# A vision block on one core: a weight's low part on GpSimd, an earlier rounding, and an embedding on both column halves

## The diff under test

It does three things. VectorE's `low_win_a` goes; GpSimd makes the same low part in two halves, after the bias's low part and ahead of its copy of the first expert weights. ScalarE rounds and keeps the first tile between the two casts of the projection weights instead of after both, and VectorE's `cut(0, 0)` moves from behind `low_win_b` to the place of `low_win_a`. The last tile (64 tokens) is embedded with even terms in rows 0 to 63 of its bank and odd terms in rows 64 to 127, and VectorE adds the two halves with one more addition.

```diff
@@ GpSimd
             pool.wait_ge(bias_lo, 1)
+            pool.wait_ge(win_hi, 1)
+            for c in (slice(0, 2 * D), slice(2 * D, 4 * D)):
+                g.tensor_tensor(win_l[:, c], win_s[:, 0, c], win_h[:, 0, c].bitcast(f32), ALU.subtract).then_inc(win_lo, 1)
             pool.wait_ge(ld_w1[0], 16)
             pool.wait_ge(xn_ready[0], 6)
             g.tensor_copy(w1_h[:, :, :W1P], piece1(0)).then_inc(w1_first, 1)
@@ ScalarE
             cut_high(win_h[:, 0, :], win_s[:, 0, :], win_hi)
+            cut_tile(0, 0, tr_done, 2)
+            keep(0, 2)
             deviation(2)
             cut_high(win_h[:, 1, :], win_s[:, 1, :], win_hi)
-            cut_tile(0, 0, tr_done, 2)
-            keep(0, 2)
             cut_tile(0, 1, tr_done, 3)
@@ VectorE
             def embed(t):
                 rows = TT[t][1]
                 dve.wait_ge(tok_done, t + 1)
-                v.tensor_tensor(h_s[:rows, t, :], bank[t % 2][:rows, :D], tokb_s[:rows, :], ALU.add).then_inc(h_ready, 1)
+                op = v.tensor_tensor(h_s[:rows, t, :], bank[t % 2][:rows, :D], tokb_s[:rows, :], ALU.add)
+                if stacks(t):
+                    op.then_inc(h_half, 1)
+                    dve.wait_ge(h_half, 1)
+                    op = v.tensor_tensor(h_s[:rows, t, :], bank[t % 2][rows:2 * rows, :D], h_s[:rows, t, :], ALU.add)
+                op.then_inc(h_ready, 1)
                 stats(0, (t,), h_s)
...
-            def low_win_a():
-                dve.wait_ge(win_hi, 1)
-                v.tensor_tensor(win_l[:, :], win_s[:, 0, :], win_h[:, 0, :].bitcast(f32), ALU.subtract).then_inc(win_lo, 1)
...
             embed(2)
-            low_win_a()
+            cut(0, 0)
             normalise(2)
             embed(3)
             low_win_b()
-            cut(0, 0)
             cut(0, 1)
@@ TensorE, embed(t)
-                    last = mm(bank[t % 2][:n, :D], x_s[:, KP * s + k * n:KP * s + (k + 1) * n], tokw_s[:, k, :],
-                              start=k == 0, stop=k == KP - 1)
+                    parts = 2 if stacks(t) else 1
+                    row = n * (k % parts)
+                    last = mm(bank[t % 2][row:row + n, :D], x_s[:, KP * s + k * n:KP * s + (k + 1) * n], tokw_s[:, k, :],
+                              start=k < parts, stop=k >= KP - parts)
@@ TensorE, project(0) and the first gate
-                    pe.wait_ge(win_lo, 2)
+                    pe.wait_ge(win_lo, 3)
```

More of the change, by code:

```diff
@@ L239, in build @@
             sem, ["b2_blank", "sel_blank", "ghl_blank", "second_blank", "folded"])
-        eps_set, lg_set, spec_ev, h_ready, h2_ready, ones_set = map(
-            sem, ["eps_set", "lg_set", "spec_ev", "h_ready", "h2_ready", "ones_set"])
+        eps_set, lg_set, spec_ev, h_half, h_ready, h2_ready, ones_set = map(
+            sem, ["eps_set", "lg_set", "spec_ev", "h_half", "h_ready", "h2_ready", "ones_set"])
         xt_ready, nb_ready = sem("xt_ready"), sem("nb_ready")
```

## The computation

```python
h = x_patches @ W.T + b                        # 576 x 768 -> 576 x 192
n = (h - mean(h)) / sqrt(var(h) + 1e-5)        # layer norm over 192 features
proj = n @ w_in + b_in                         # 192 -> 4 * 192
x_proj, z_proj, v1, v2 = split(proj, 4)
conv = depthwise_conv1d(x_proj, filt)          # long filter made from 64 basis functions
h = h + (conv * v1 * v2 * silu(z_proj) + x_short) @ w_out + b_out
h = h + moe(layernorm(h))                      # 8 experts, top 2, hidden size 288, exact gelu
```

## Baseline

| What | Value |
|---|---|
| time, median of 3 runs | 103.14 us (101.86 to 103.46) |
| the profiled execution's own time | 102.28 us |
| its span in the profile | 100.5 us |
| TensorE matmul busy | 95.6 us (95%) |
| TensorE weight load busy | 89.0 us (89%) |
| VectorE busy | 76.8 us (76%) |
| ScalarE busy | 61.6 us (61%) |
| GpSimd busy | 62.1 us (62%) |
| chain that ended last: TensorE / VectorE | 77% / 15% |
| granted TensorE clock | 1.0 of full speed |

### One profiled run, no edit

How to read it: one execution, slowest core, us unless ns; L and a number is a source line. 1 busy time by engine, 2 the same in 40 slices (tenths; PEclk the granted TensorE clock), 3 DMA queues, 4 the chain that set the end, 5 groups by cost and what they waited for, 6 DMA issues and landing times.

```text
span 100.5 us, 2155 instructions
## 1 busy us (share of the span) xinstructions
PE 95.6 (95%) x714; PEld 89.0 (89%) x714; DVE 76.8 (76%) x220; ACT 61.6 (61%) x144; POOL 62.1 (62%) x92
## 2 busy tenths in 40 slices
PE   5999999999999999999999999999999999999980
PEld 2399986999998898988999999999998999999970
DVE  3006899989989937999997957999975687788890
ACT  0531489789897897983889965346556444667000
POOL 7943017475959769899369664198775377649000
PEclk9999999999999999999999999999999999999999
DMA  2999999992000000000000000000020000000003
GB/s 26 385 404 417 313 365 397 393 387 82 0 0 3 7 0 0 0 3 7 0 0 0 0 0 7 3 0 0 0 78 0 7 0 3 0 0 0 0 7 98
DMA packets 4275, 8.52 MB, mean 85 GB/s; under 512 B 506, under 2 KB 1960, under 8 KB 4264
## 3 DMA queue, kind: packets, MB, share of 16 engines
q1 hardware_dynamic: 3654, 7.48, 20.8%
q10 hardware_dynamic: 578, 0.89, 2.4%
q0 software_dynamic: 32, 0.02, 0.1%
HBM read 7.94 MB, written 0.44 MB: 83 GB/s over the span
## 4 chain that ended last, share of the span: by engine, by line
PE 77%; DVE 15%; issue 3%; ACT 2%; DVEq 0%
PE bank L1054 31%; PE bank L1261 6%; PE bank L1268 5%; PE bank L1267 5%; PE bank L1266 5%; PE bank L1153 4%; PE bank L1060 4%; PE bank L1078 3%; PE bank L1264 3%; DVE x_s L788 2%; DVE st L713 2%; PE bank L1273 1%; DVE xtl L750 1%; DVE h_s L725 1%; PE bank L1272 1%
## 5 line engine op out<-in xcount | busy, mean ns | idle before, releaser
L662 ACT ACTIVATE x_s<-bank,pk 128x256 f32<-128x256 f32 (+1 forms) x36 | 17.9, 497 | 17.8 <-PE bank L1054 17.7
L502 POOL TENSOR_TENSOR gmhl<-x_s,gmhl 128x256 fp32r<-128x256 f32 (+1 forms) x36 | 19.1, 558 | 10.8 <-ACT gmhl L676 10.8
L932 DVE SCALAR_TENSOR_TENSOR h_both<-bank,gt,h_both 128x192 f32<-128x192 f32 (+2 forms) x47 | 21.1, 472 | 5.5 <-PE bank L1275 2.7
L1054 PE MATMUL bank<-xth,w_h 128*128 128x256 f32 (+1 forms) x72 | 21.8, 309 | 0.1
L1054 PE MATMUL bank<-xtl,w_h 128*128 128x256 f32 (+1 forms) x72 | 20.1, 295 | 0.0
L676 ACT ACTIVATE gmhl<-x_s 128x256 fp32r<-128x256 f32 (+1 forms) x36 | 15.6, 437 | 0.5 <-PE bank L1268 0.5
L1054 PEld LDWEIGHTS bank<-xth,w_h 128*128 128x128 f32 x72 | 13.6, 188 | 0.9 <-ACT x_s L662 0.5
L1054 PEld LDWEIGHTS bank<-xtl,w_h 128*128 128x128 f32 x72 | 13.5, 188 | 0.0
L1268 PE MATMUL bank<-w_hl,gmhl 128*128 128x192 f32 (+1 forms) x42 | 11.5, 273 | 0.0
L1267 PE MATMUL bank<-w_hl,gmhl 128*128 128x192 f32 (+1 forms) x42 | 11.5, 273 | 0.0
L1266 PE MATMUL bank<-w_hl,gmhl 128*128 128x192 f32 (+1 forms) x42 | 11.4, 272 | 0.0
(11 more groups left out here) (159 smaller groups left out, 249.2 us busy)
## 6 DMA issues: line engine op xcount, KB each, us to landing
stage<-w SPq DMA_DIRECT2D x6, 384.0 KB, 10.0
stage<-w SPq DMA_DIRECT2D x6, 288.0 KB, 12.1
x_s<-xt SPq DMA_DIRECT2D x3, 384.0 KB, 6.2
win_s<-win SPq DMA_DIRECT2D x1, 768.0 KB, 8.2
x_s<-xt SPq DMA_DIRECT2D x3, 192.0 KB, 4.4
tokw_s<-tokw ACTq DMA_DIRECT2D x1, 384.0 KB, 5.0
tokw_s<-tokw ACTq DMA_DIRECT2D x1, 288.0 KB, 3.9
out<-h_both SPq DMA_DIRECT2D x3, 96.0 KB, 1.7
```

Source lines behind the costliest of these rows:

```text
L502: last = g.tensor_tensor(gmhl[:, i % RING, dst], whole[:, src], gmhl[:, i % RING, src].bitcast(f32), ALU.subtract)
L662: nc.scalar.activation(ge[:, i % GE_RING, :w], bank[6 + i % 2][:, :w], ACT.Gelu, bias=par_s[:, P_B1 + j:P_B1 + j + 1]).then_inc(gelu_done, 1)
L932: return v.scalar_tensor_tensor(acc, src, gt[:n, t, e:e + 1], acc, ALU.mult, ALU.add)
L1054: last = mm(dst, a, b, start=start and k == 0, stop=stop and k == len(terms) - 1)
```

## Expected

At 12.9 to 17.5 us it took TensorE as nearly always busy and VectorE's rounded tiles as ending its last wait. 0.6 less 0.35 us, some 0.3 us, carries to the end: 102.7 us, range 101.4 to 103.5.

## On the chip

Change in run time: +1.4%.

The changed kernel took 103.49 us (median of 4 runs, 103.19 to 104.65) against 102.72 us before (4 runs, 101.86 to 103.46). The ratio is 1.0139, with a 95% interval of 1.0090 to 1.0189: slower, by about 1.4 us.

The account below looks back on a forecast made before the run.

Parts of the forecast that it names:

- 0.6 us gained by the new order: First projection, 17.47 us: earlier first-tile rounding and a VectorE rid of one weight subtraction start it about 0.6 us earlier.
- 0.35 us paid for a second addition: VectorE, ahead of the second projection's low part: the last embedding's extra addition gives back about 0.34 us.
- the sign: Whole kernel: faster, 102.7 us; faster by over 2% 0.07, within 2% 0.89, slower by over 2% 0.04.
- the step that failed: Before the first projection: VectorE's 0.93 us weight subtraction goes to GpSimd, which stood idle there for 6.30 us.
- the wrong need: TensorE before the first projection: it can follow the earlier start only if the last embedding shrinks from 2.16 us.
- estimate 1.1: TensorE's last embedding: on two column halves at once it takes 1.1 us instead of 2.16, which is enough.
- The way to the other side: GpSimd's two subtractions finish after the projection could have started, delaying its later work; with the extra addition, about 103.7 us.

## Afterwards

### Why the prediction was wrong

The prediction said 102.7 us, within 2%: 0.6 us gained by the new order, 0.35 us paid for a second addition, so some 0.3 us less than the 103.14 us before (which makes 102.8 us; for the last tenth it had no term). The time was 103.49 us, slower than before by 1.4% (0.9 to 1.9%). That it lies just inside the stated range of 101.4 to 103.5 us is no success: the sign was wrong.

Times below are counted from VectorE's first addition for tile 0, which the change does not touch. "The first projection" is TensorE's first product with the projection weights, and "the last" the fourth such product for the convolution's input, taken by the start of its low part on VectorE; behind it nothing more is won or lost: in six of the seven other profiles VectorE's last group of additions is earlier or later than in the kernel before by the same amount, within 0.03 us (the seventh is the one whose granted clock fell). In the changed order the start of the first projection also moves with the arrival of the weights, by 0.17 us and more between profiles; that part is taken out where it is said.

**The main cause: GpSimd's subtractions were not free; they stopped VectorE.** The prediction took 0.93 us off VectorE and put it on a GpSimd that had been idle for 6.30 us, at no cost to VectorE. That is the step that failed. While GpSimd subtracted (12.36 to 14.50 us), VectorE's subtraction for tile 0 took 0.77 us instead of 0.42 and the third tile's first normalising step 0.83 instead of 0.35, on the very path that the change wanted to shorten: 0.83 us lost for 0.93 taken off. With the subtractions left out and the rest of the change kept, both rows were short again and the first projection started 1.00 us sooner, the last one 1.11 us sooner; without the weights' earlier arrival in that run it is 0.83 us, just the two rows, and 0.94 us. With the last tile in one column half instead, leaving the subtractions out gave 0.83 us and 1.09 us, counted in the same way. That is the larger part of the 1.3 us by which the changed kernel's stages lag behind those of the kernel before. The times point the same way (ratio to the kernel before 1.0139 with the subtractions, 1.0030 without), but their intervals overlap.

The rows look like a lock rather than a sharing: in four profiles the held normalising step ends 0.08 to 0.09 us after GpSimd does (14.58 after 14.50, 14.92 after 14.83, 14.63 after 14.54, 14.38 after 14.29). The Trainium skill, SBUF — State Buffer, section "Who interferes with whom", says that VectorE and GpSimd share a port pair, which a VectorE instruction needs when it has two SBUF inputs (for the second of them) or runs in a two-port mode, and that the second to issue "fully blocks". The trace agrees that the step was blocked: 0.83 us for a step of 0.35. In which mode that step ran, with a single tile as input, no row shows.

The profile of the kernel before already showed such a hold, the other way round, and the prediction did not use it: GpSimd's power of 128x1 values took 1.27 us when it started beside VectorE's subtraction for the second weight part, and 0.55 us later on.

```profile
15.66 0.96 DVE L770 TENSOR_TENSOR win_h<-win_s,win_h 64x768 fp32r<-64x768 f32 x1
15.78 1.27 POOL L428 TENSOR_TENSOR rs<-mv,minus_half 128x1 f32<-128x1 f32 x1 [0.22 <-DVE mv L720]
...
33.90 0.55 POOL L428 TENSOR_TENSOR rs<-mv,minus_half 128x1 f32<-128x1 f32 x1
```

It ended at 17.05 us, 0.43 us after that subtraction (16.62 us), and it is 1.27 or 1.28 us long at this place in all eight profiles.

**The order that was meant to help.** The prediction had the first projection start 0.6 us earlier. With GpSimd's subtractions left out it started 0.66 us earlier (8.85 us against 9.51), and with the two column halves undone as well 0.52 us earlier (8.99 us); there the low part of the last projection started 0.46 us earlier than in the kernel before. So the earlier rounding and the lighter VectorE were rightly read; the gain was eaten by the means. In the time this kernel is not clearly ahead: its ratio to the kernel before is 0.9972 (0.9912 to 1.0033).

**The two column halves: the wrong need, and a price too small.** The prediction said that TensorE could follow only if the last embedding shrank. It shrank to 1.20 us (estimate 1.1), but it was not needed: with GpSimd's subtractions left out, TensorE started the first projection 5.21 us after ScalarE's first weight cast with the embedding at 2.16 us, and 5.20 us after it with the halves. For their second addition the prediction set 0.35 us. Put alone on the kernel before, the halves made the last tile's transpose 0.76 us later and the last projection 0.74 us later, with 0.7% on the time (-0.1 to 1.5%). The addition pushes back the low part for the second projection by 0.50 us, and with it TensorE, which then waits 0.3 us for it and 0.2 us for the last tile. On the changed kernel, undoing the halves gave back 0.44 us, and 0.62 us with the weights' later arrival in that run taken out.

**The sum.** At the last projection, with the weights' arrival taken out: order, 0.46 us gained. GpSimd's subtractions: 0.94 us lost with the halves in place, 1.09 us without. Halves: 0.62 us lost with the subtractions in place, 0.77 us without. Either way round this gives 1.25 us, and with 0.04 us for the arrival of the weights the 1.29 us between the kernel before and the changed one (25.42 less 24.13); from there it is carried whole to the end (93.84 less 92.54 is 1.30 us).

**The way to the other side.** The prediction named GpSimd too, but for finishing too late, which it priced at about 103.7 us. It finished at 14.50 us, 2.9 us ahead of the first projection, and then waited 0.48 us for VectorE before its next copy. It was never late; it was in the way. That 103.7 us lies near the measured time is luck.

What is shown is the place of about 1.3 us in the trace, twice over. How much of it the time keeps is less sure: the changed kernel run again on another chip was 0.6% slower than the kernel before, on few runs. The scatter of up to 3% between executions has causes of its own that were not followed up: in one profile TensorE's granted clock fell to 0.50, its 1.2 GHz level, for some 3 us while it was busy, in another one of the last output writes took 4.0 us to land instead of 2.0.

### What to carry to other kernels

Moving work from VectorE to an idle GpSimd is a gain only if GpSimd does not then hold up what VectorE does meanwhile: look at which of VectorE's instructions will run beside the moved ones, not at how long GpSimd stood idle, and look in the profile of before for rows of the two engines that are long only when they run side by side. Before an engine's work is shortened, check whose row ends the last wait there; TensorE's saved 0.96 us turned into a longer wait, and the addition that paid for it stood on the path. And compare profiles from an event that the change can't touch: the first loads had shifted these by 0.4 us, and the arrival of one more load moved the first projection of the changed order by up to 0.75 us between profiles, enough to pass for an effect.

### What the hardware showed that was not expected

- The hold on GpSimd can hang on a tenth of a microsecond. Its power of 64x1 values for the last tile took 0.55 us in the kernel before and 1.25 us in the changed one, with the same operands. It was long in the four profiles where VectorE's 0.41 us subtraction of two SBUF operands started 0.42 or 0.43 us behind it, and ended 0.41 or 0.42 us after that subtraction each time (20.75 to 21.16 in the changed kernel). It was short in the three where the subtraction started 0.33 to 0.37 us behind it, and in the one where the subtraction had been moved away. So less than a tenth of a microsecond decided about 0.7 us; why just there is open. GpSimd's row starts first each time, and yet it is the one that waits, which the order of issue in the rule cited above from the Trainium skill does not give. The end of that row was worth only 0.16 us here, as TensorE was then busy with the second projection.
- The change tied VectorE to a load. In the changed kernel the chain of the profile that ended last goes back through those held steps to the arrival of the projection weights (start, length, what):

```profile
3.33 8.02 DMA win_s<-win
11.38 0.84 ACT win_h L523
...
12.87 0.77 DVE xtl L758
13.75 0.83 DVE xn L742
```

  A run in which the weights were cast 0.56 us sooner, counted from VectorE's first addition, started its first projection 0.56 us sooner.
- Two column halves of the array made six float32 matmuls of 64 columns 1.8 times as fast: 2.16 to 1.20 us.
